# A decoder layer on one core: other order of loads, weight folding at the head of TensorE's order, products with the identity, other PSUM banks for two late FFNs, new orders on all engines

### What does this kernel compute?

```python
x = layernorm(x + attn(x))
x = layernorm(x + xattn(x, ctx))
x = layernorm(x + ffn(x))

def attn(x):          # 16 heads of 8, linear: no softmax
    q = elu(x @ Wq + bq) + 1;  k = elu(x @ Wk + bk) + 1;  v = x @ Wv + bv
    k = k / sqrt(sum(k * k over a head) + 1e-6)
    y = x + (q k^T v, by head) @ Wo + bo
    return (y - mean) / sqrt(var + 1e-6) * gamma + beta

def xattn(x, ctx):    # 16 heads of 64
    return concat(softmax((x Wq) (ctx Wk)^T / 8) (ctx Wv)) @ Wo

def ffn(x):           # inner width 352; inputs and weights rounded to FP4, in blocks of 16 with a scale
    h = silu(fp4(x) @ fp4(w_gate)^T) * (fp4(x) @ fp4(w_up)^T)
    return fp4(h) @ fp4(w_down)^T
```

### Which lines change?

The five bias and scale rows were one load to all 128 partitions; now the two rows for key and value load first, to 33 partitions, and the other three load later under a semaphore of their own. The context moves to ScalarE's queue, ahead of the value weights. TensorE opens with twelve products of the identity with itself (once the identity is there), then both halves of G, then key, value and query of element 0. More products with the identity stand in the last part, 32 in four places. The FFNs of elements 13 and 15 use the banks of the scores (S) instead of F. The written orders of SyncE, GpSimd, ScalarE, VectorE and TensorE are new throughout; the steps in them are the same ones.

```diff
-        kv_bias, bo_beta, gamma_row = rows[:, 0:2 * P], rows[:, 2 * P:4 * P], rows[:, 4 * P:5 * P]
+        NBR = 33
+        kv_bias, bo_beta, gamma_row = rows[0:NBR, 0:2 * P], rows[:, 2 * P:4 * P], rows[:, 4 * P:5 * P]
...
-        kv_bias_high = fold[0][:, 0:2 * P]
+        kv_bias_zero, kv_bias_high = fold[1][:, 0:2 * P], fold[0][0:NBR, 0:2 * P]
...
-        hc = F[:, :].rearrange("p (t n) -> p t n", t=T)[:, :, 0:I]
-        hr = F0[:, NK * P:NK * P + NH]
+        FFN_IN_S = (13, 15)
+
+        def ffn_banks(b):
+            return (S0, S1) if b in FFN_IN_S else (F0, F1)
+
+        def hc(b):
+            return (S if b in FFN_IN_S else F)[:, :].rearrange("p (t n) -> p t n", t=T)[:, :, 0:I]
+
+        def hr(b):
+            return ffn_banks(b)[0][:, NK * P:NK * P + NH]
...
+        WARM = 12
...
+            sp.dma_start(kv_bias, attn_rows[0:2 * P].partition_broadcast(NBR)).then_inc(aw_loaded, 16)
+            sp.dma_start(bq_col[:, :], bq_in.rearrange("(p a) -> p a", a=1)).then_inc(aw_loaded, 16)
             load_xT(0)
             sp.dma_start(w_attn[:, :], attn_w).then_inc(aw_loaded, 16)
-            sp.dma_start(bq_col[:, :], bq_in.rearrange("(p a) -> p a", a=1)).then_inc(aw_loaded, 16)
-            sp.dma_start(rows[:, :], attn_rows.partition_broadcast(P)).then_inc(aw_loaded, 16)
+            load_xT(1)
             load_x(0)
-            sp.dma_start(ctx_f[:, :], ctx_t).then_inc(ctx_loaded, 16)
+            sp.dma_start(rows[:, 2 * P:5 * P], attn_rows[2 * P:5 * P].partition_broadcast(P)).then_inc(rows_loaded, 16)
+            load_x(1)
             sp.dma_start(wvoT[:, 1, :, :], wo_in.rearrange("(j p) n -> p j n", p=P)).then_inc(o_loaded, 16)
-            load_xT(1)
-            load_x(1)
             sp.dma_start(fw, fw_in).then_inc(fw_loaded, 16)
...
             act.dma_start(wqkT[:, 0, :, :], wq_t).then_inc(qk_loaded, 16)
             act.dma_start(wqkT[:, 1, :, :], wk_t).then_inc(qk_loaded, 16)
+            act.dma_start(ctx_f[:, :], ctx_t).then_inc(ctx_loaded, 16)
             act.dma_start(wvoT[:, 0, :, :], wv_t).then_inc(v_loaded, 16)
...
             def x_plus_rows(b):
                 pool.wait_ge(x_loaded[b % NXB], 16 * (b // NXB) + 16)
-                pool.wait_ge(aw_loaded, AW)
+                pool.wait_ge(rows_loaded, 16)
...
             biases()
-            k_features(0)
-            context_cut(0)
-            context_cut(1)
-            k_sums(0)
             g_cut_high(0, 0)
             g_cut_high(0, 1)
+            context_cut(0)
             g_keep_low(0, 0)
+            context_cut(1)
+            g_keep_low(0, 1)
             g_cut_high(1, 0)
+            k_features(0)
             g_cut_high(1, 1)
...
             def project_kv(b):
+                if b == 0:
+                    pe.wait_ge(const_made, CONSTS)
+                    pe.wait_ge(bias_made, BIASES)
...
-                for m, bk in enumerate((F0, F1)):
+                for m, bk in enumerate(ffn_banks(b)):
...
-            pe.wait_ge(const_made, CONSTS)
-            pe.wait_ge(bias_made, BIASES)
+            def keep_warm(bank, n):
+
+                for _ in range(n):
+                    te.matmul(bank[:, 0:P], ident[:, :], ident[:, :], start=True, stop=True, skip_group_check=True)
+
+            pe.wait_ge(const_made, 5)
+            keep_warm(A1, WARM)
+            g_product(0)
+            g_product(1)
             project_kv(0)
-            g_product(0)
             pe.wait_ge(fk_made, 1)
             project_q(0)
-            g_product(1)
...
+            keep_warm(A2, 3)
             down(10)
...
+            keep_warm(F0, 8)
+            gate_up(14, 1)
...
+            keep_warm(TP0, 4)
             h_transpose(14)
...
+            keep_warm(TP0, 17)
             h_transpose(15)
             pe.wait_ge(yf_made, 15)
             down(15)
```

More of the change, by code:

```diff
@@ new lines, in _ @@
+            probabilities(10, 0)
+            shift_of("post", 12)
+            fold_halves(10, 1)
+            x_dequantise(7)
+            variance_eps("cross", 9)
+            minus_mean("cross", 9)
+            probabilities(10, 1)
+            rstd_of("cross", 9)
+            h_dequantise(5)
+            shift_of("cross", 9)
+            minus_mean("attn", 13)
+            variance_eps("attn", 13)
+            rstd_of("attn", 13)
+            fold_halves(11, 0)
+            shift_of("attn", 13)
@@ new lines, in _ @@
+            times_gamma(13)
+            probabilities(11, 0)
+            plus_x_beta(13)
+            k_norm(15)
+            x_plus_rows(15)
+            fold_halves(11, 1)
+            minus_mean("post", 13)
+            variance_eps("post", 13)
+            rstd_of("post", 13)
+            variance_eps("ffn", 5)
+            minus_mean("ffn", 5)
+            rstd_of("ffn", 5)
+            probabilities(11, 1)
+            shift_of("ffn", 5)
+            shift_of("post", 13)
+            h_dequantise(6)
@@ L1237, in _ @@
-            keep_kvo(8)
-            q_exp(8)
+            keep_xfT(2)
+            gate_tanh(1, 1)
+            q_negative(7)
+            q_exp(7)
+            keep_kvo(7)
+            softmax_exp(4, 1)
+            keep_vo(5)
+            post_norm(6, 0)
+            h_magnitudes(1)
+            post_norm(6, 1)
+            keep_x1T(5)
+            keep_pT(4, 0)
+            q_negative(8)
+            cross_norm(3, 0)
+            q_exp(8)
+            cross_norm(3, 1)
+            keep_pT(4, 1)
@@ L1239, in _ @@
+            gate_tanh(2, 0)
+            softmax_exp(5, 0)
+            attn_norm(7, 0)
+            ffn_norm(0, 0)
+            x2_magnitudes(3)
+            ffn_norm(0, 1)
+            attn_norm(7, 1)
+            keep_hT(1)
+            keep_kvo(8)
+            softmax_exp(5, 1)
+            gate_tanh(2, 1)
+            keep_pT(5, 0)
             keep_x1T(6)
-            keep_pT(5, 0)
+            q_negative(9)
+            q_exp(9)
             post_norm(7, 0)
             post_norm(7, 1)
-            q_negative(9)
@@ L1244, in _ @@
-            q_exp(9)
-            keep_hT(2)
+            keep_vo(6)
+            h_magnitudes(2)
+            keep_xfT(3)
+            keep_pT(5, 1)
+            keep_kvo(9)
+            attn_norm(8, 0)
+            k_exp(10)
+            attn_norm(8, 1)
             softmax_exp(6, 0)
-            keep_kvo(9)
+            keep_v(10)
+            gate_tanh(3, 0)
+            k_squares(10)
+            act.wait_ge(ya_made, 10)
             k_sums_eps(10)
             k_guess_squared(10, 0)
-            keep_x1T(7)
+            keep_hT(2)
@@ L1261, in _ @@
+            h_magnitudes(3)
+            keep_vo(7)
+            x2_magnitudes(4)
+            k_exp(11)
+            keep_v(11)
+            keep_pT(6, 0)
+            k_squares(11)
+            softmax_exp(7, 0)
+            q_negative(10)
+            keep_pT(6, 1)
+            keep_kvo(10)
+            q_exp(10)
             post_norm(8, 0)
-            q_negative(10)
+            k_sums_eps(11)
             post_norm(8, 1)
-            q_exp(10)
-            keep_pT(6, 0)
-            softmax_exp(7, 0)
@@ new lines, in _ @@
+            attn_norm(10, 1)
+            k_exp(13)
+            keep_v(13)
+            act.wait_ge(kvT_kept, 12)
+            k_sums_eps(12)
+            softmax_exp(8, 0)
+            k_squares(13)
+            keep_pT(7, 1)
+            k_guess_squared(12, 0)
+            k_miss_squared(12, 0)
+            keep_x1T(9)
+            k_guess_squared(12, 1)
+            k_miss_squared(12, 1)
+            keep_kvo(11)
+            k_sums_eps(13)
+            post_norm(10, 0)
+            post_norm(10, 1)
@@ L1364, in _ @@
-            softmax_exp(10, 1)
-            h_magnitudes(6)
-            x2_magnitudes(7)
-            keep_x1T(11)
+            keep_kvo(12)
+            cross_norm(6, 0)
+            softmax_exp(9, 0)
+            keep_pT(8, 1)
+            cross_norm(6, 1)
+            h_magnitudes(4)
+            keep_x1T(10)
+            post_norm(11, 0)
+            x2_magnitudes(6)
+            post_norm(11, 1)
+            keep_vo(10)
+            k_exp(14)
+            softmax_exp(9, 1)
+            keep_v(14)
@@ new lines, in _ @@
+            ffn_norm(3, 0)
+            keep_pT(9, 0)
+            k_squares(14)
+            ffn_norm(3, 1)
+            act.wait_ge(kvT_kept, 14)
+            k_sums_eps(14)
+            keep_xfT(5)
+            attn_norm(12, 0)
+            keep_hT(4)
+            q_negative(13)
+            k_guess_squared(14, 0)
+            attn_norm(12, 1)
+            q_exp(13)
+            gate_tanh(5, 0)
+            k_miss_squared(14, 0)
+            softmax_exp(10, 0)
+            k_guess_squared(14, 1)
@@ L1368, in _ @@
+            keep_pT(9, 1)
+            k_miss_squared(14, 1)
+            cross_norm(7, 0)
+            cross_norm(7, 1)
+            keep_kvo(13)
+            gate_tanh(5, 1)
             ffn_norm(4, 0)
             ffn_norm(4, 1)
+            x2_magnitudes(7)
+            softmax_exp(10, 1)
+            post_norm(12, 0)
```

(294 more changed lines are left out.)

2484 lines of the change are left out of this document (1070 added, 1414 removed).

### Where does the old version spend its time?

One profiled execution on the slowest core, in us unless ns is written; L12 is line 12 of the kernel. 1 busy time (PEld: TensorE's weight loads), 2 busy tenths in 40 slices (PEclk: granted clock), 3 DMA queues, 4 the chain that ended last, 5 costly groups with the idle time before them and its releaser, 6 DMA issues.

```text
span 403.0 us, 6989 instructions
## 1 busy us (share of the span) xinstructions
PE 354.8 (88%) x2025; PEld 258.9 (64%) x2025; DVE 297.2 (74%) x814; ACT 251.0 (62%) x526; POOL 263.1 (65%) x441
## 2 busy tenths in 40 slices
PE   0689998899999999999999999999999999967433
PEld 0468864567676676767776758677858757656132
DVE  0479665676697888858876899778798888887652
ACT  0356777767768486857667687668785674564222
POOL 3230153998949977899887786797977756663122
PEclk9999999999999999999999999999999999999958
DMA  7700000000000000101000000000000000000000
GB/s 239 254 26 2 15 15 14 26 28 15 14 15 14 14 28 0 54 14 28 26 15 0 16 0 2 13 15 0 15 13 2 14 15 6 9 15 11 15 0 28
DMA packets 13236, 10.51 MB, mean 26 GB/s; under 512 B 1040, under 2 KB 12304, under 8 KB 13200
## 3 DMA queue, kind: packets, MB, share of 16 engines
q1 hardware_dynamic: 12768, 8.51, 7.2%
q10 hardware_dynamic: 432, 1.57, 1.1%
HBM read 7.98 MB, written 2.10 MB: 25 GB/s over the span
## 4 chain that ended last, share of the span: by engine, by line
PE 35%; POOL 25%; issue 23%; DVE 7%; ACT 7%; DMA 2%; POOLq 0%; SPq 0%; ACTq 0%; DVEq 0%
PE S L2543 5%; PE F L2585 5%; PE A L2570 4%; POOL pe L391 4%; POOL fold L385 3%; PE TP L2533 3%; POOL hv L401 2%; POOL xb L369 2%; DMA rows<-in_attn_rows 2%; PE TP L2561 2%; POOL x L428 2%; PE F L2477 2%; PE A L2496 2%; PE S L2552 2%; PE TP L2477 2%
## 5 line engine op out<-in xcount | busy, mean ns | idle before, releaser
L391 POOL TENSOR_TENSOR pe<-pe,srec 128x1024 f32<-128x1024 f32 x32 | 60.9, 1904 | 11.4 <-DVE srec L1691 11.1
L2570 PEld LDWEIGHTS A<-wvoT,wqkT 128*128 128x128 f32 x512 | 60.3, 192 | 7.2 <-issue 3.1
L2570 PE MATMUL A<-wvoT,wqkT 128*128 128x128 f32 x512 | 61.8, 276 | 3.0 <-issue 1.2
L2543 PE MATMUL S<-M,x1T 128*128 128x512 f32 x128 | 61.1, 600 | 0.7 <-ACT pe L969 0.4
L385 POOL TENSOR_TENSOR fold<-pe 128x512 f32<-128x512 f32 x32 | 40.7, 1271 | 16.0 <-ACT pe L969 15.9
L2585 PE MATMUL F<-w_gu,xfT 128*128 128x352 f32 x128 | 43.8, 465 | 3.8 <-DVE h L1730 2.5
L1680 DVE TENSOR_REDUCE smax<-S 128x16 fp32r<-128x1024 f32 x32 | 38.8, 1212 | 2.4 <-PE S L2543 2.4
L969 ACT ACTIVATE pe<-S 128x1024 f32<-128x1024 f32 x32 | 32.6, 1020 | 8.7 <-PE S L2552 8.6
L974 ACT ACTIVATE wqkT<-TP 128x1024 f32<-128x1024 f32 x32 | 32.6, 1020 | 8.0 <-PE TP L2561 7.7
L401 POOL TENSOR_TENSOR hv<-hv,ham 128x704 f32<-128x704 f32 x16 | 22.2, 1388 | 20.2 <-DVE hv L1756 20.2
L2543 PEld LDWEIGHTS S<-M,x1T 128*128 128x128 f32 x128 | 22.3, 190 | 19.9 <-issue 16.9
(11 more groups left out here) (172 smaller groups left out, 853.1 us busy)
## 6 DMA issues: line engine op xcount, KB each, us to landing
xT<-in_x_t SPq DMA_DIRECT2D x16, 128.0 KB, 2.1
x_sb<-in_x SPq DMA_DIRECT2D x16, 128.0 KB, 2.1
out<-yf SPq DMA_DIRECT2D x16, 128.0 KB, 1.8
M<-in_fw SPq DMA_DIRECT2D x1, 560.0 KB, 8.8
wqkT<-in_wq_t ACTq DMA_DIRECT2D x1, 512.0 KB, 4.3
wqkT<-in_wk_t ACTq DMA_DIRECT2D x1, 512.0 KB, 5.8
wvoT<-in_wv_t ACTq DMA_DIRECT2D x1, 512.0 KB, 7.7
ctx_f<-in_ctx_t SPq DMA_DIRECT2D x1, 512.0 KB, 9.5
```

The costliest lines, as they stand in the source:

```text
L391: ge.tensor_tensor(w, w, spread(srec[n % 2][:, :], HX, R), ALU.mult).then_inc(pn_made, 1)
L2543: last = te.matmul(S[:, half * BANK:half * BANK + BANK], x1T[b % 2][:, t * P:t * P + P], M[:, b // BH, HC * half:HC * half + HC, b % BH * ...
L2570: last = te.matmul(A2[:, t * P:t * P + P], pT[n % 2][:, j, :], vo[b % 2][:, j, :], start=(j == 0), stop=(j == NJ - 1))
```

### What were the times without the change?

| | |
|---|---|
| time, median of 3 runs | 403.55 us (401.02 to 404.55) |
| the profiled execution | 404.81 us, span 403.0 us, granted clock 0.981 |
| busy: TensorE products | 354.8 us, 88% |
| busy: VectorE (DVE) / GpSimd (POOL) / ScalarE (ACT) | 297.2 / 263.1 / 251.0 us |
| TensorE busy, 0 to 16 us | 2.58 us |
| TensorE busy, 30 to 60 us | 30.0 us |
| TensorE busy, 60 to 80 us | 17.2 us |
| TensorE busy, 80 to 320 us (six stretches of 40 us) | 38.90, 39.86, 39.45, 38.83, 39.98, 38.99 us |
| TensorE busy, 320 to 360 us | 36.8 us |
| TensorE busy, 360 to 380 us | 13.5 us |
| TensorE busy, 380 to 403 us | 7.3 us; granted clock 0.55 up to 390 us, 0.76 behind |
| longest waits | GpSimd for ky 29.3 us in 5 waits, GpSimd for hv 20.2 us in 7, ScalarE for its first input 16.0 us, TensorE for the bias rows 13.4 us |

### What did the forecast say?

The prediction took TensorE to bound the kernel over its middle (at least 97% busy from 30 to 60 and 80 to 320 us). Sum: 403.5 - 7 - 2 - 2 + 0.5 = 393 us, range 386.5 to 400.5 us.

### Did it help?

Run time went down by 3.3%.

The changed kernel takes 390.4 us (389.62 to 391.21, median of 4 runs) against 404.05 us: the ratio is 0.967, 95% interval 0.964 to 0.970, so 13.65 us less. The profiled executions have spans of 387.9 and 403.0 us. Every ratio leaves out executions over 1.5% above the fastest of the same kernel.

What follows compares the result with a forecast made beforehand.

Steps and rivals of the forecast that it cites:

- the opening: Start of the kernel: with the folding first, M can start near 15.5 to 17 us instead of 23.8; 7 us won.
- identity products at the end: Last stretch, where TensorE ran at half rate: warm products restore the rate of downs and transposes; 2 us won.
- the other PSUM banks of two late FFNs: End: other banks for FFN 13 and 15 let the rounding of 14 start before the gate of 15 is through; 2 us won.
- the reordered middle: Middle of the kernel: effect of the new orders unknown, plus or minus 3 us; charged as 0.5 us lost.
- the two ends: Start and end of the kernel: the only places to win, since the change takes away no TensorE work in the middle.
- the path from the folding to M: Opening: folding at 7 to 10 us, DVE's cuts, GpSimd's 2.6 us low part of ctx; M near 15.5 to 17 us.
- an opening's gain is kept: Behind the opening: TensorE is full right behind M's start, so most of the 7 us won is kept.
- The way to the other side: Strongest counter-case: TensorE waits 3% more in the middle, 12 us, and warm products delay real ones by 3 us; 407 us.
- Its second half: Second part of the counter-case: warm products delay real ones by 3 us.

### Why the prediction came close, and which of its terms were off

The forecast was 393 us (386.5 to 400.5), and 390.4 us was measured against 404.05 before. It was made of 7 us for the opening, 2 us for identity products at the end, 2 us for the other PSUM banks of two late FFNs and a loss of 0.5 us in the reordered middle. The direction and the two ends as places of gain were right. That the sum came so near is partly luck: by medians the opening was put 1.9 us too high, the identity products 1.0 us and the banks with the orders 4.4 us too low, and these errors partly cancel.

**The main cause is threefold.** New orders and the two banks together bring 5.9 us (398.7 against 404.5 us with the opening and the identity products taken out again), the opening about 5 us (395.5 us with the old one put back in the changed kernel, 390.4 with the new), the identity products of the last part 3.0 us (393.4 us without them). 5.9 + 5.1 + 3.0 = 14.0 us, against 13.65 measured. The sizes are loose. The first is 4 to 13 us by the ratio 0.979 (interval 0.968 to 0.990). The other two compare medians of different sets of runs; each taken against the kernel before as it ran beside them, the opening is worth 6.2 us and the products 4.1 us. So that the sum comes out checks it only to a few us.

**Opening: forecast 7 us, measured 5.1, and 2.8 when put alone into the kernel before.** In this opening the weight folding G stands at the head of TensorE's order and the loads are reordered. The forecast had the products M begin at 15.5 to 17 us; they begin at 18.45, 5.3 us earlier than before. The step that failed is the path from the folding to M. The forecast put the folding at 7 to 10 us and let DVE's cuts of G follow, with 2.0 us per half, and GpSimd's addition at about 11 us, and it had no term for ScalarE. In the trace DVE's first cut starts only at 12.38 us, behind its bias steps. These start at 10.92 us, no earlier than before, though the bias rows were put first in the queue, because the semaphore they wait for also counts the 256 KB of attention weights, which moved behind the bias rows and landed 8.7 us after their issue at 2.17 us. A half takes DVE 2.6 us (1.3 of cutting, and 0.68 us twice for the low parts, of which the forecast counted one). GpSimd's addition starts at 12.83 us. ScalarE waits for DVE's cut, then loads a table for 1.28 us from 13.17 us and makes the high parts and the key's exponential; so DVE's key features start at 17.32 us, the query product that needs them at 17.79, and M behind it at 18.45. The other inputs of M were there at 17.37 us, when GpSimd had made the low part of the context; so the query ahead of M costs at most about 1 us.

By the traces, then, the win is not that the biases come sooner; it comes from the folding having been done at 7.5 to 9.6 us, while DVE still waited, instead of standing between key and query. Neither splitting that semaphore nor undoing the loads and the folding one by one was tried. That an opening's gain is kept, since TensorE is full behind it, was right in the traces: with the new opening alone, all the maxima of scores and the FFN residuals up to element 14 came 5.1 to 5.3 us earlier; with the old one put back in the changed kernel M came 4.6 us and FFN 12 4.6 us later.

**The twelve products at the very start** end at 6.5 us, and the two foldings behind them run at full rate (1.16 and 1.06 us instead of 2.08). But the foldings end at 9.6 us and nothing uses them before 12.38 us, when DVE makes its first cut. TensorE then idled 2.85 us, and from 15 to 21 us its granted clock was 0.50 (1.2 GHz) and the first six M products took 3.12 us. By the trace, then, they are worth nothing; they weren't taken out alone.

**Identity products at the end: forecast 2 us, measured 3.0.** Without them TensorE idles 5.26 us ahead of the last transposes, its granted clock is 0.50, and transposes and down take 1.51 + 2.90 us instead of 0.88 + 1.58. The Trainium skill, TensorE: Matmul & The Clock Gate, section "What's actually happening", says that the low clock is the default and that activity releases it; by that rule, the trace agrees, 0.50 after idling and 0.97 to 1.00 with the identity products. The mechanism of this term was right and its size by the median slightly low: the lower rate also holds up down of 13 (2.90 instead of 1.58 us) and the second gate of 15, so h of 15 is ready 2.7 us later in the trace without the products. Against that, the eight products ahead of the second gate of 14 delay it by 1.8 us. The size is loose, as one of the four executions without the products took 389.4 us, less than the median with them.

**Banks and orders: forecast 1.5 us together (2 won, 0.5 lost), measured 5.9. This is the mis-sized term.** The forecast took the banks for a small overlap at the end and the orders for noise. They are one thing. The new orders run the attention of the last elements early: the last scores are done at 323.0 instead of 350.5 us. TensorE is fuller from 60 to 340 us (4.5 instead of 7.5 us idle), but the FFNs of 13 to 15 are left nearly alone at the end, where each is a chain through ScalarE, DVE and GpSimd and TensorE waits for them. With the old opening, no identity products and all FFNs in one bank that end takes 46.0 us from FFN 12's residual on (35.2 before). The gate of 14 has to wait 6.0 us for the rounding of 13 and then takes 2.72 instead of 1.35 us, and the downs of 13 and 15 take 2.90 instead of 1.58 us; a wait of 8.1 us for the rounding of 14 is there too, but the kernel before has it as well. The kernel then takes 406.7 us, 2.1 us more than before. With 13 and 15 in the banks that the scores no longer need, it takes 398.7 us. So with this one-bank order of the end the new orders lose 2.1 us, and the banks return 8.0 by medians. The Trainium skill, Perfetto Trace Analysis, Matmul Optimizations, advises to use all eight PSUM banks for parallelism; the two runs here agree, with 8.0 us between them. Which engine's new order does what wasn't taken apart, nor a better one-bank order tried. With the identity products and the new opening in place, the one bank even costs 17.7 us (408.1 us), since eight of the products then stand 3.78 us in front of a real gate and seventeen 4.7 us in front of the last transposes.

**The way to the other side** that was named, new orders that make TensorE wait 3% more in the middle, did not happen: TensorE waits less there. Its second half, identity products that delay real ones by 3 us, came to 1.8 us at one gate in the changed kernel, and to more as soon as one bank was taken away. (Added to the forecast's other terms, its 12 and 3 us give 407.5 us, not 407.)

### What carries over to other kernels?

Moving a load to the head of a queue wins only if nothing else counted by the same semaphore moves back: look for the releaser of the first consumer, not for the load. An order that finishes one kind of work early is worth what the kind that is left can overlap; judge it together with the buffers that fall free, and undo both separately and together. Products that only keep the clock up are free where they stand ahead of a wait that lasts longer than they do. Behind the wait they delay the real ones (1.8 us here), and they are paid in full when the wait goes away or moves.

### What did the runs show of the hardware that wasn't expected?

Executions of the same kernel end up to 5 us apart, together with the mean granted clock: without the identity products at the end three executions took 393.4 to 394.4 us at a mean granted clock of 0.956 to 0.957, and one 389.4 us at 0.976. With the products all four lie within 1.6 us, at 0.982 to 0.986. With the old opening as well and no identity products the changed kernel took 393.1 us at 0.985 once and 398.1 to 399.3 us at 0.965 to 0.966 three times. So besides the median the products seem to take away most of the spread, as far as four executions show it.

The granted clock of a stretch and the rate of the products in it needn't agree: in the kernel before, the first foldings ran at half rate (2.08 us for 16 products, 1.16 at full rate) while the trace showed a granted clock of 1.00 from 13 to 20 us. The duration of equal products tells more than the clock row.
